# Attention over edges, last layer: logits by chunk and head in rows, maxima and exponentials there, gates from a table

## The edit

The targets' terms become the weights (8 columns padded to 32) and the comparison matrix is what moves; a second product with the identity adds the sources' terms into the same sums. So the logits come out in rows by chunk and head, four chunks beside each other in the array (strips of 32 rows), two in a row, 128 x 250. Leaky ReLU, scans, maximum, subtraction and exponentials all work on that shape. Four transposes bring exponentials and maxima back to columns. The gates are computed once, in the feed-forward stage before, stored in memory, and loaded for each block. On TensorE the aggregation of the block before now comes ahead of the transposes, the weighing is in two halves, and the comparison matrices are built in two halves.

```diff
@@ -1237,8 +1238,9 @@
     pw = width + 2 * heads
     cw = width // heads
     blocks = NC // CB
-    S = {n: m.sem(f"{tag}_{n}") for n in ("m", "xr", "lg", "dc", "pt", "mx", "pm", "d", "ex", "v", "agg", "r")}
+    S = {n: m.sem(f"{tag}_{n}") for n in ("z0", "m", "z", "mx", "ex", "b", "v", "agg", "r")}
     s_db = [m.sem(f"{tag}_db{b}") for b in range(2)]
+    s_gl = [m.sem(f"{tag}_gl{b}") for b in range(2)]
     s_gt = [m.gather_sem(f"{tag}_gt{g}") for g in range(GB)]
     s_st = [m.sem(f"{tag}_st{b}") for b in range(2)]
     c_dve, c_act = m.sem(f"{tag}_dve"), m.sem(f"{tag}_act")
@@ -1247,22 +1249,20 @@
             return st.enter_context(nc.sbuf_tensor(f"{tag}_{name}", shape, dt))
         gt = [sb(f"gt{g}", [P, CB, vw]) for g in range(GB)]
         dstb = [sb(f"dstb{b}", [P, CB, P], I32) for b in range(2)]
-        er = [sb(f"er{b}", [P, CB, heads]) for b in range(2)]
+        er = [sb(f"er{b}", [P, CB, 32]) for b in range(2)]
         same = [sb(f"same{g}", [P, CB, P]) for g in range(GB)]
-        dcol = [sb(f"dcol{b}", [P, CB, heads]) for b in range(2)]
-        z = sb("z", [P, hb])
-        lg = [sb(f"lg{b}", [P, hb]) for b in range(2)]
-        dr = sb("dr", [hb, P])
-        gate = sb("gate", [hb, P + 1])
-        fwd, bwd = sb("fwd", [hb, P]), sb("bwd", [hb, P])
-        mx = [sb(f"mx{b}", [hb, P]) for b in range(2)]
-        dd = [sb(f"dd{b}", [P, CB, heads]) for b in range(2)]
+        gate = [sb(f"gate{b}", [128, 2 * P + 1]) for b in range(2)]
+        lg, fwd = sb("lg", [128, 2 * P]), sb("fwd", [128, 2 * P])
+        mx = [sb(f"mx{b}", [128, 2 * P]) for b in range(2)]
+        dd = [sb(f"dd{b}", [128, 2 * P]) for b in range(2)]
         out = [sb(f"out{b}", [P, CB, pw]) for b in range(2)]
-        ps_a = st.enter_context(nc.psum_tensor(f"{tag}_pa", [P, 512], F32))
-        ps_t = st.enter_context(nc.psum_tensor(f"{tag}_pt", [128, 512], F32))
+        ps_z = st.enter_context(nc.psum_tensor(f"{tag}_pz", [128, 512], F32))
+        ps_b = st.enter_context(nc.psum_tensor(f"{tag}_pb", [P, 512], F32))
         ps_o = [st.enter_context(nc.psum_tensor(f"{tag}_po{j}", [P, 512], F32)) for j in range(2)]
         att = AttentionRows(nc, m, st, *weights)
-        MO, EO = 2 * 128, 3 * 128
+        ex_col = ps_b[:, 0:256].rearrange("p (c w) -> p c w", c=CB)[:, :, 0:heads]
+        mx_col = ps_b[:, 256:512].rearrange("p (c w) -> p c w", c=CB)[:, :, 0:heads]
+        gates_v = m.gates.rearrange("k (u q) n -> q k u n", q=4)
         dst_v = m.dst.rearrange("(k n) -> k n", n=CB * P)
         rows_v = rows.rearrange("(k c p) w -> k p c w", c=CB, p=P)
         pieces_v = pieces.rearrange("(k c p) w -> k p c w", c=CB, p=P)
@@ -1271,14 +1271,19 @@
         @block.sync
         def _(sp):
             sp.wait_ge(m.s_zero, 480)
+            sp.wait_ge(S["z0"], 4)
             with sp.Fori(0, blocks // 2) as i:
                 for b in range(2):
                     k = 2 * i + b
                     sp.wait_ge(S["m"], free(k))
                     spray(sp, dstb[b].rearrange("p c e -> p (c e)"),
                           dst_v[k].unsqueeze(0).to_broadcast([P, CB * P]), s_db[b])
-                    sp.wait_ge(S["xr"], free(k))
-                    spray(sp, er[b][:], rows_v[k], s_db[b])
+                    sp.wait_ge(S["z"], free(k))
+                    spray(sp, er[b][:, :, 0:heads], rows_v[k], s_db[b])
+                    sp.wait_ge(S["mx"], free(k))
+                    for q in range(4):
+                        sp.dma_start(gate[b][32 * q:32 * q + heads, 0:2 * P].rearrange("p (u n) -> p u n", u=2),
+                                     gates_v[q][k].unsqueeze(0).to_broadcast([heads, 2, P])).then_inc(s_gl[b], 16)
             for x in ahead:
                 x.begin(sp)
 
@@ -1318,137 +1323,116 @@
         @block.vector
         def _(dve):
             ch = Chain(dve, c_dve)
+            for b in range(2):
+                dve.memset(er[b][:], 0.0).then_inc(S["z0"], 1)
+                dve.memset(gate[b][:], -BIG).then_inc(S["z0"], 1)
             dve.sem_inc(S["m"], DEPTH)
-            dve.sem_inc(S["v"], DEPTH)
+            dve.sem_inc(S["v"], 4 * DEPTH)
             dve.sem_inc(S["mx"], DEPTH)
-            dve.sem_inc(S["lg"], DEPTH)
-            dve.sem_inc(S["d"], 2 * DEPTH)
-            ch.link(dve.memset(gate[:], -BIG))
-            def same_dst(x):
-                dve.wait_ge(s_db[x.b], 64 * x.half + 64)
-                dve.wait_ge(S["agg"], CB * free(x.k))
-                for c in range(CB):
+            def same_dst(x, part):
+                if part == 0:
+                    dve.wait_ge(s_db[x.b], 64 * x.half + 64)
+                    dve.wait_ge(S["agg"], CB * free(x.k))
+                for c in range(part * CB // 2, (part + 1) * CB // 2):
                     ins = dve.tensor_scalar(same[x.g][:, c, :], dstb[x.b][:, c, :], m.dstT[:, bass.ds(x.k * CB + c, 1)],
                                             None, ALU.is_equal)
-                ins.then_inc(S["m"], 1)
-                dve.wait_ge(S["pt"], free(x.k))
-                dve.sem_inc(m.s_pass, 1)
-                dve.tensor_copy(dcol[x.b][:], m.dstT[:, bass.ds(x.k * CB, CB)].unsqueeze(2)
-                                .to_broadcast([P, CB, heads])).then_inc(S["dc"], 1)
-            def logits(x):
-                dve.wait_ge(S["xr"], ready(x.k))
-                dve.wait_ge(s_gt[x.g], 16 * CB * (x.quart + 1))
-                ch.link(dve.tensor_tensor(z.rearrange("p (c h) -> p c h", c=CB),
-                                          ps_a[:, 0:hb].rearrange("p (c h) -> p c h", c=CB),
-                                          gt[x.g][:, :, width:vw], ALU.add))
-                dve.scalar_tensor_tensor(lg[x.b][:], z[:], 0.2, z[:], ALU.mult, ALU.max).then_inc(S["lg"], 1)
+                if part == 1:
+                    ins.then_inc(S["m"], 1)
 
             def maxima(x):
 
-                dve.wait_ge(S["pt"], ready(x.k))
-                ch.link(dve.tensor_copy(dr[:], ps_t[0:hb, 128:128 + P]))
-                ch.link(dve.tensor_tensor(gate[:, 1:P], dr[:, 1:P], dr[:, 0:P - 1], ALU.is_equal))
-                ch.link(dve.tensor_scalar(gate[:, 1:P], gate[:, 1:P], 2 * BIG, -BIG, ALU.mult, ALU.add))
-                ch.step(dve.tensor_tensor_scan(fwd[:], gate[:, 0:P], ps_t[0:hb, 0:P], -BIG, ALU.min, ALU.max))
-                ch.link(dve.tensor_tensor_scan(bwd[:, ::-1], gate[:, P:0:-1], ps_t[0:hb, 0:P][:, ::-1], -BIG,
+                dve.wait_ge(S["z"], ready(x.k))
+                dve.wait_ge(S["ex"], free(x.k))
+                dve.wait_ge(S["b"], free(x.k))
+                dve.wait_ge(s_gl[x.b], 64 * x.half + 64)
+                z, b = ps_z[:, 0:2 * P], x.b
+                ch.link(dve.tensor_scalar(dd[b][:], z, 0.2, None, ALU.mult))
+                ch.link(dve.tensor_tensor(lg[:], dd[b][:], z, ALU.max))
+                ch.step(dve.tensor_tensor_scan(fwd[:], gate[b][:, 0:2 * P], lg[:], -BIG, ALU.min, ALU.max))
+                ch.link(dve.tensor_tensor_scan(mx[b][:, ::-1], gate[b][:, 2 * P:0:-1], lg[:, ::-1], -BIG,
                                                ALU.min, ALU.max))
-                dve.wait_ge(S["pm"], free(x.k))
-                dve.tensor_tensor(mx[x.b][:], fwd[:], bwd[:], ALU.max).then_inc(S["mx"], 1)
-            def shift(x):
-                b = x.b
-                dve.wait_ge(S["pm"], ready(x.k))
-                dve.wait_ge(S["ex"], free(x.k))
-                dve.tensor_tensor(dd[b].rearrange("p c h -> p (c h)"), lg[b][:], ps_t[0:P, MO:MO + hb],
-                                  ALU.subtract).then_inc(S["d"], 1)
-                dve.wait_ge(s_st[b], 32 * x.half)
-                dve.tensor_copy(out[b][:, :, vw:pw], ps_t[0:P, MO:MO + hb].rearrange("p (c h) -> p c h", c=CB)
-                                ).then_inc(S["d"], 1)
+                ch.link(dve.tensor_tensor(mx[b][:], fwd[:], mx[b][:], ALU.max))
+                dve.tensor_tensor(dd[b][:], lg[:], mx[b][:], ALU.subtract).then_inc(S["mx"], 1)
 
             def weigh(x):
 
-                dve.wait_ge(S["ex"], ready(x.k))
-                v = gt[x.g][:, :, 0:width].rearrange("p c (h k) -> p c h k", h=heads)
-                dve.tensor_tensor(v, v, ps_t[0:P, EO:EO + hb].rearrange("p (c h) -> p c h", c=CB).unsqueeze(3)
-                                  .to_broadcast([P, CB, heads, cw]), ALU.mult).then_inc(S["v"], 1)
+                dve.wait_ge(S["b"], ready(x.k))
+                dve.wait_ge(s_st[x.b], 32 * x.half)
+                dve.tensor_copy(gt[x.g][:, :, width:vw], ex_col).then_inc(S["v"], 1)
+                for c in (slice(0, CB // 2), slice(CB // 2, CB)):
+                    v = gt[x.g][:, c, 0:width].rearrange("p c (h k) -> p c h k", h=heads)
+                    dve.tensor_tensor(v, v, ex_col[:, c].unsqueeze(3).to_broadcast([P, CB // 2, heads, cw]), ALU.mult
+                                      ).then_inc(S["v"], 1)
+                dve.tensor_copy(out[x.b][:, :, vw:pw], mx_col).then_inc(S["v"], 1)
 
```

(88 more changed lines are left out.)

## The computation

```python
def _gat_conv(x, src, dst, W, att_src, att_dst, bias, heads, out_dim, concat):
    n = x.shape[0]
    h = (x @ W.T).reshape(n, heads, out_dim)          # heads 8, out_dim 32
    a_s = jnp.sum(h * att_src, axis=-1)
    a_d = jnp.sum(h * att_dst, axis=-1)
    logits = jax.nn.leaky_relu(a_s[src] + a_d[dst], NEG_SLOPE)
    m = jax.ops.segment_max(logits, dst, num_segments=n)
    e = jnp.exp(logits - m[dst])
    den = jax.ops.segment_sum(e, dst, num_segments=n)
    alpha = e / (den[dst] + 1e-16)
    out = jax.ops.segment_sum(alpha[:, :, None] * h[src], dst, num_segments=n)
    ...
```

## The kernel as it stood

| what | value |
|---|---|
| median time, three runs | 6737.01 us (6699.84 to 6742.81) |
| profiled execution, its own time | 6686.03 us |
| its span | 6684.3 us |
| stretch of the last edge layer | 4353 to 5960 us, 1607 us |
| engines in one trip (four blocks), 5000.00 to 5064.20 us | PE 55.28, PEld 36.29, DVE 44.04, ACT 26.09, POOL 38.80 us busy |
| granted TensorE clock in that trip, share of full speed | 0.89 |
| share of the DMA engines' time in that trip | 0.68 |
| reciprocal on VectorE, line 2460 (mixer, once a trip) | 3278 ns |

### One profiled run, no edit

One profiled execution on the slowest core, in us unless ns is written; L12 is line 12 of the kernel. 1 busy time (PEld: TensorE's weight loads), 2 busy tenths in 40 slices (PEclk: granted clock), 3 DMA queues, 4 the chain that ended last, 5 costly groups with the idle time before them and its releaser, 6 DMA issues. The chain is left out here.

```text
span 6684.3 us, 98887 instructions
## 1 busy us (share of the span) xinstructions
PE 4641.2 (69%) x24142; PEld 3467.3 (52%) x24142; DVE 4500.5 (67%) x11168; ACT 1862.2 (28%) x4782; POOL 3413.6 (51%) x2761
## 2 busy tenths in 40 slices
PE   5656666666257666665489678788888888870398
PEld 3446556555156565555278433355555555540256
DVE  6477877776367887776645456666666666657784
ACT  0222222222022232222233122234433434420122
POOL 0478888884778888884300210165655656524000
PEclk8866666666566666666599889888888988885698
DMA  8144444442244444443100100176666667634101
GB/s 290 32 104 104 103 107 104 102 107 61 52 104 104 102 108 110 101 105 71 32 1 1 29 14 0 29 174 162 169 162 166 165 166 169 161 93 103 29 0 42
DMA packets 981162, 641.20 MB, mean 96 GB/s; under 512 B 751733, under 2 KB 892309, under 8 KB 981059
## 3 DMA queue, kind: packets, MB, share of 16 engines
q1 hardware_dynamic: 467907, 260.72, 15.7%
q0 software_dynamic: 198592, 175.45, 12.6%
q10 hardware_dynamic: 314560, 203.84, 11.3%
HBM read 408.21 MB, written 228.57 MB: 95 GB/s over the span
## 5 line engine op out<-in xcount | busy, mean ns | idle before, releaser
L1000 POOL DMA_INDIRECT e_gt<-tl,srcT x1600 | 2011.7, 1257 | 510.4 <-issue 482.6
L1291 POOL DMA_INDIRECT e_gt<-th,srcT x800 | 970.5, 1213 | 1038.2 <-PE e_po L1435 434.4
L1126 PE MATMUL e_pa<-e_er,e_same 125*125 125x64 f32 x3200 | 508.5, 328 | 68.1 <-DVE e_same L1042 68.1
L1126 PEld LDWEIGHTS e_pa<-e_er,e_same 125*125 125x125 f32 x3200 | 507.6, 248 | 88.8 <-DVE e_same L1042 69.0
L1151 PE MATMUL e_po<-e_vals,e_same 125*125 125x68 f32 x3200 | 535.6, 331 | 0.0
L1151 PEld LDWEIGHTS e_po<-e_vals,e_same 125*125 125x125 f32 x3200 | 505.8, 244 | 23.8 <-issue 1.2
L648 POOL DMA_INDIRECT edge_rows<-tb_own,tb_slot x100 | 119.1, 1191 | 738.3 <-issue 646.6
L1435 PE MATMUL e_po<-e_gt,e_same 125*125 125x264 f32 x1600 | 467.4, 416 | 17.0 <-ACT e_out L1472 5.2
L1194 ACT ACTIVATE e_out<-e_po 125x272 f32<-125x272 f32 x400 | 157.5, 394 | 1059.0 <-PE e_po L1151 1053.4
L1042 DVE TENSOR_SCALAR e_same<-e_dstb,dstT 125x125 f32<-125x125 int32 x1600 | 387.6, 352 | 20.3 <-DMA e_er<-edge_rows 15.2
L2595 ACT ACTIVATE ar_fT<-ar_pf 128x500 f32<-128x500 f32 x400 | 218.4, 585 | 568.1 <-PE ar_pf L2499 565.1
(11 more groups left out here) (579 smaller groups left out, 10427.6 us busy)
## 6 DMA issues: line engine op xcount, KB each, us to landing
e_dstb<-in_dst_dram SPq DMA_DIRECT2D x300, 437.5 KB
pieces<-e_out ACTq DMA_DIRECT2D x100, 952.0 KB
pieces<-e_out ACTq DMA_DIRECT2D x200, 252.0 KB
e_er<-edge_rows SPq DMA_DIRECT2D x200, 224.0 KB
e_gt<-tl,srcT POOLq DMA_INDIRECT x1600, 3.0
edge_rows<-zero ACTq DMA_DIRECT2D x25, 1000.0 KB, 24.1
e_dstb<-in_dst_dram SPq DMA_DIRECT2D x300, 50.8 KB
e_gt<-th,srcT POOLq DMA_INDIRECT x800, 4.4
```

The lines of the kernel that those rows point to most:

```text
L1000: pool.indirect_dma_start(out=gt[k % GB][:, c, :], out_offset=None, in_=table, in_offset=bass.IndirectOffsetOnAxis(ap=m.srcT[:, k * CB + c ...
L1126: mm = pe.matmul(ps_a[:, c * rw:(c + 1) * rw], same[x.g][:, c, :], er[x.b][:, c, :], start=True, stop=True)
L1291: pool.indirect_dma_start(out=gt[k % GB][:, c, :], out_offset=None, in_=table, in_offset=bass.IndirectOffsetOnAxis(ap=m.srcT[:, k * CB + c ...
```

## A guess before measuring

TensorE was taken to set the pace of the last edge layer (55.3 of 64.2 us per four blocks). -4.65 + 0.54 + 2.5 + 0.4 = -1.2 us per block, -120 us, gates 5 us: about -115 us, 6620 us, between 6500 and 6745.

## Timing with the edit

Run time went up by 1.2%.

The kernel became slower: 6805.38 us median (6803.39 to 6816.96, four runs) against 6734.62 us of the kernel before (6699.84 to 6742.81, four runs), a ratio of 1.0119 with a 95% interval of 1.0081 to 1.0156. The forecast was 6620 us, faster. The profiled span is 6801.7 us against 6684.3 us, and the last edge layer takes nearly all of that: its first comparison matrix starts at 4323 us in both, its last product of the aggregation at 6072 us, not 5959 us.

What follows compares the result with a forecast made beforehand.

Steps and rivals of the forecast that it cites:

- 4.65 us per block leave TensorE: Last edge layer, TensorE: old comparison-weight products with their idle time (3.5 us), transposes (0.62 us), maxima's transpose with wait (0.53 us) go.
- the new products cost 2.5 us: Last edge layer, TensorE: 32 added passes of 125 columns on 32-wide strips, 0.08 us each, 2.5 us per block.
- one way to a slower kernel: Strip products not overlapping (4.3 us) and later maxima holding the aggregation 1.5 us: +1.7 us per block, 6905 us; slower: 0.10.
- four transposes cost 0.54 us: Last edge layer, TensorE: four added transposes per block, 0.54 us at 1.07 us for eight.
- The step that failed: Last edge layer: VectorE has room, but exponentials come later against the aggregation, its second half behind them on ScalarE; 0.4 us per block.
- the gates cost 5 us in the stage before: Feed-forward stage: computing the gates there adds some 5 us in all.

## Afterwards

### Why the prediction was wrong

The forecast was about 115 us less, 6620 us; the kernel took 6805.38 us, 71 us more than before. The main cause: the change made the load of the targets' terms late, and VectorE waited for it at a place where it didn't need it. Before, TensorE read those terms one block ahead, so their buffer came free a step earlier. After, it reads them in the block's own step; the load for the block two later is issued when these logits are done; and the comparison matrices wait for it, since it counts on the same semaphore as the target numbers that they do need. Behind the matrices stand the maxima, the exponentials and half of the evacuations of the aggregation (TensorE's sums of the weighted rows). VectorE waited 242.6 us for that load in 83 blocks, and the aggregation 307.0 us for the evacuations, 3.7 us per block. With a semaphore of its own for the load, and nothing else changed, the kernel took 6449.03 us, 0.9625 of the kernel before, where the change as made took 1.0119 of it.

Point by point:

- That 4.65 us per block leave TensorE was right. The old products, their transposes and their waits (110.7 us of idle time over 89 blocks; in one trip of four blocks 2.96 of 5.04 us, which ended at 5043.97 us, right behind VectorE's reciprocal and logits from 5039.88 to 5043.86 us, though the trace names nothing there) are gone, and the new products show 0.0 us of idle time.
- That the new products cost 2.5 us was too much. The 32 passes of 125 columns, on strips 32 wide that stand side by side in the array, in pairs that add to the same strip, took 0.88 us from their first start to the next group's (5051.30 to 5052.18 us), 0.03 us each, where full transposes of 125 columns took 0.13 us each. The Trainium skill says in "TensorEngine Tiling (Array Packing)", section Key Properties, that different tiles can load weights and multiply in parallel; the trace agrees, by that 0.03 against 0.13 us. I named one way to a slower kernel: passes on a strip that don't overlap (4.3 us), together with later maxima that hold the aggregation for 1.5 us. The first part didn't come about, the second did, at 3.7 us.
- That four transposes cost 0.54 us was about right with the own semaphore, 0.43 us (from 5048.55 to 5048.98 us); after the change they took 0.99 us in one block (5063.13 to 5064.12 us), at a lower granted clock, behind an idle TensorE.
- The step that failed: VectorE has room, so exponentials that come later against the aggregation cost 0.4 us. The direction of the loss was seen; its size was 3.7 us per block, and the 0.4 us had no row behind it. VectorE's extra work, the reason that I gave, isn't the cause: with the same scans of 0.68 us and 250 columns, the own semaphore brings the wait down to 0.8 us. I followed the engines' order and the data from engine to engine, but not what frees the buffer of each load, so a load that moved by one step wasn't in the sum.
- That the gates cost 5 us in the stage before was about right as work (VectorE's busy time between 3150 and 4320 us went from 662.82 to 666.78 us) and nothing on the path: the edge layer starts at 4323 us in both.

The sum without the failed step nearly fits: 4.65 us taken away, 0.88 and 0.43 us added, 1.1 us of waits left in the aggregation (74.0 and 29.0 us over 94 blocks) make 2.2 us per block; the stretches give 16.1 us per block before (1450 us for 89.8 blocks) and 13.8 us with the own semaphore (1300 us for 94.4), 2.4 us less. That fit is in part luck, since two terms that the sum leaves out cancel. TensorE's products that the change didn't touch took 10.8 us per block before and 10.1 us with the own semaphore (TensorE's busy time less the exchanged products), at a granted clock of 0.90 and 1.00, and its other waits went from 0.76 to 1.25 us, 0.53 us of that behind VectorE in the mixer's rows (49.5 us over 94 blocks). So part of what the kernel with the own semaphore gains on the kernel before is clock, which the forecast hadn't counted.

Exchanging ScalarE's order instead, evacuations ahead of the exponentials, moved most of the wait to the transposes: 1.0224 of the kernel before. With the own semaphore as well it took 0.9915, not 0.9625. Leaving out nearly all gate loads gained nothing, 1.0184.

The Trainium skill's "DMA: Bandwidth & Descriptors", section Rules for kernel authors, says to issue a load early and to wait on its semaphore late. The trace agrees on the second half: issued at 5052.60 us and waited for at once, the load held VectorE until 5055.10 us; issued no earlier, but waited for only by its real reader in a later step, it cost nothing that the trace shows (the logits had 0.0 us of idle time before them).

### What to carry to other kernels

When a reader of a buffer moves to a later step, follow what refills that buffer: the refill moves with it, and whoever waits for the refill waits longer. Loads with different readers should have semaphores of their own, or the reader of the early one waits for the late one. Where an engine goes through its work in one fixed order, look at what stands behind a wait: here the products that wanted the load a step later weren't held up at all, but maxima, exponentials and evacuations were.

### What the runs showed of the hardware

The granted clock of the stretch differed between the kernels, and I hadn't put that into the sum. Stretch 4400 to 5700 us (busy us of PE, PEld, DVE, ACT, POOL with counts, granted clock as a share of full speed, DMA share, GB/s), before the change, after it, and with the own semaphore:

```profile
4400.00:5700.00 1300.00, 1121.37 (x6176) 740.98 (x6173) 883.76 (x2188) 523.00 (x1302) 778.03 (x642) 0.89 0.68 166
```

```profile
4400.00:5700.00 1300.00, 963.41 (x7039) 644.74 (x7037) 879.91 (x1878) 478.78 (x1141) 733.97 (x596) 0.89 0.60 156
```

```profile
4400.00:5700.00 1300.00, 1079.00 (x8918) 719.67 (x8918) 1105.47 (x2382) 607.60 (x1444) 927.55 (x758) 1.00 0.76 198
```

At 1.00 TensorE stays at 2.4 GHz, at 0.89 it spends part of the stretch at 1.2 GHz. After the change, behind 4.29 us of idle time, the last four records of an aggregation took 1.86 us and the two transposes of the maxima 0.63 us; with the own semaphore, behind 2.18 us of idle time, they took 1.16 and 0.38 us. After the change:

```profile
5061.48 1.86 PE L1422 MATMUL e_po<-e_gt,e_same 125*125 125x264 f32 x4 [4.29 <-ACT e_out L1455]
5063.13 0.63 PE L1413 MATMUL e_pb<-ident,e_dd 128*125 128x128 f32 x2
5063.56 0.63 PE L1413 MATMUL e_pb<-ident,e_mx 128*125 128x128 f32 x2
```

With the own semaphore:

```profile
5021.72 1.16 PE L1424 MATMUL e_po<-e_gt,e_same 125*125 125x264 f32 x4 [2.18 <-ACT e_out L1457]
5022.71 0.38 PE L1415 MATMUL e_pb<-ident,e_dd 128*125 128x128 f32 x2
5022.94 0.38 PE L1415 MATMUL e_pb<-ident,e_mx 128*125 128x128 f32 x2
```

So the wait was paid for twice. TensorE's busy time was 12.9 us per block after the change (1073.9 us over 83 blocks, 4400 to 5850 us) and 11.4 us with the own semaphore (1079.0 over 94.4), for the same products.

The length of the gap alone doesn't decide. After the change, two other aggregations went on like this:

```profile
4712.49 1.16 PE L1422 MATMUL e_po<-e_gt,e_same 125*125 125x264 f32 x4 [3.78 <-ACT e_out L1455]
4761.79 2.12 PE L1422 MATMUL e_po<-e_gt,e_same 125*125 125x264 f32 x4 [2.19 <-ACT e_out L1455]
```

Nor does idle time in sum: per block TensorE idled 2.2 us before the change and 2.3 us with the own semaphore, at 0.90 and 1.00. Before the change the old products slowed down once in four blocks, behind 2.96 us of idle time: 16 records took 3.50 us there, with 0.50 granted from 5044 to 5048 us, and 1.81 us at 5063.15 us, with 1.00 granted from 5056 to 5064 us. What decides when the clock falls isn't shown by these runs. The Trainium skill's "TensorE: Matmul & The Clock Gate", section HAM oscillation, describes waits between bursts of products behind which the next burst starts throttled. The trace agrees in part, by the slow records behind 4.29 us and the fast ones behind 3.78 us of idle time.
